# Attention and experts in one program block, padding rows copied from DRAM, with the reordering that goes with it

### What is the reference?

```python
# retention attention, 8 heads, key width 16, value width 32
q, k, v, g = x @ wq, x @ wk * KEY_DIM ** -0.5, x @ wv, x @ wg       # then by heads
qr, kr = q * cos + rotate_every_two(q) * sin, k * cos + rotate_every_two(k) * sin
qk = einsum('bhik,bhjk->bhij', qr, kr) * decay_mask                 # causal
qk = qk / clip(abs(qk.sum(-1, keepdims=True)), 1.0, None)
out = einsum('bhij,bhjd->bihd', qk, vr)
out = out * rsqrt(mean(out * out, -1, keepdims=True) + EPS)
x = layernorm(x + (silu(g) * out) @ wo)
# mixture of 8 experts, the two best of each token
probs = softmax(h @ router_weight.T)                                # h is x by tokens
top_v, top_i = top_k(probs, 2); top_v /= top_v.sum(-1, keepdims=True)
y = sum over the two of w * (silu(h @ gate.T) * (h @ up.T)) @ down.T
x = layernorm(x + y)
```

### What was edited?

Both blocks become one: each engine runs its attention program and goes straight on to its expert program. The expert buffers lie over attention buffers (cos, sin, wide, s32, gateT, og, gated) and over the same PSUM banks. Padding rows are copied from the input in DRAM, 10 by ScalarE's queue and 18 by SyncE's, as soon as the last counts are placed, ahead of the table. The summed queries and keys have three buffers; their transposes and ScalarE's reading of them come after the values and the squares. Scatters of the first two batches go two a step in place of four; the last batch but one has its prefix sums in another bank, earlier. In the experts, the scaling moves from ScalarE to VectorE, and GpSimd computes no shift.

Without lines that only change in indentation or in names:

```diff
 # attention
-    qk_tok = [... for i in range(2)]
+    qk_tok = [... for i in range(3)]           # users index it by n % 3
 # TensorE, step n
-                if ahead:
-                    transpose_qk(n + 2)
                 if main:
                     values(n)
                 if ahead:
+                    transpose_qk(n + 2)
                     project_v(n + 2)
+                batch = batch_at(n, 2)
+                if batch is late_batch:            # routers[-2]
+                    batch.prefix(pe, ps_s[3], ident)
                 if not odd:
                     project_logits(n)
-                batch = batch_at(n, 2)
-                if batch:
+                if batch and batch is not late_batch:
                     pe.wait_ge(lg_read, tail(n)[2] + 1)
                     batch.prefix(pe, ps_t, ident)
 # ScalarE, step n
-                if ahead:
-                    upper_qk(n + 2)
                 if main:
                     square(n)
                 if ahead:
+                    upper_qk(n + 2)
                     read_v(n + 2)
 # GpSimd, step n
                     pool.wait_ge(rope_done, 2 * (n + 3))
-                    wait(pool, kv_done, n + 1)
-                    pool.tensor_tensor(qk_tok[n % 2]..., rot_a[:], rot_b[:], ALU.add)
+                    wait(pool, kv_done, n)
+                    pool.tensor_tensor(qk_tok[(n + 2) % 3]..., rot_a[:], rot_b[:], ALU.add)
...
-                for lag in range(3, 7):
+                for lag in range(3, 11):
                     batch = batch_at(n, lag)
-                    if batch and 4 * (lag - 3) < batch.n:
-                        batch.scatter(pool, 4 * (lag - 3), 4 * (lag - 2))
+                    if batch:
+                        each = 2 if batch.last <= NCH // 2 else 4
+                        if each * (lag - 3) < batch.n:
+                            batch.scatter(pool, each * (lag - 3), each * (lag - 2))
 # VectorE, after the steps
             routers[-1].place(dve, ps_t)
+            dve.wait_ge(placed, 2 * len(BATCHES))
+            dve.tensor_copy(T["pad_row"][:], T["count"][:]).then_inc(T["pad_known"], 1)
             routers[-1].weights(dve)
             routers[-1].row(dve)
 # experts: SyncE
-            sp.wait_ge(table_chain, 1)
+            sp.wait_ge(T["pad_known"], 1)
...
-                sp.dma_start(T["scratch"][ds(r, P), :], T["pad"][:]).then_inc(padded, 16)
+                sp.dma_start(T["scratch"][ds(r, P), :], args["pad"]).then_inc(padded, 16)
             sp.wait_ge(table_loaded, 16)
             sp.wait_ge(padded, 16 * (NCLASS + 1))
             sp.wait_ge(T["scattered"], 16 * NCH)
+            sp.wait_ge(T["wide_split"], 4)
 # experts: ScalarE
-            act.wait_ge(table_chain, TABLE_LINKS)
-            act.dma_start(table[:]..., table_i[0:TILES, :]).then_inc(table_loaded, 16)
+            act.wait_ge(T["pad_known"], 1)
...
-                act.dma_start(T["scratch"][ds(r, P), :], T["pad"][:]).then_inc(padded, 16)
+                act.dma_start(T["scratch"][ds(r, P), :], args["pad"]).then_inc(padded, 16)
+            act.wait_ge(table_chain, TABLE_LINKS)
+            act.dma_start(table[:]..., table_i[0:TILES, :]).then_inc(table_loaded, 16)
...
-                if s % 4 == 2 and 0 <= (s - 10) // 4 < QUADS:
-                    normalise((s - 10) // 4)
 # experts: GpSimd
                 pool.tensor_tensor(ln_r[i][:], ln_v[i][:], T["minus_half"][:], ALU.pow).then_inc(ln_r_done, 1)
-                pool.wait_ge(ln_r_done, 2 * q + 1)
-                pool.tensor_tensor(ln_shift[i][:], ln_mv[i][:, :, 0], ln_r[i][:], ALU.mult).then_inc(ln_r_done, 1)
 # experts: VectorE
+            def normalise(q):
+                dve.wait_ge(ln_r_done, q + 1)
+                if q >= YO:
+                    dve.wait_ge(stored[(q - YO) % HX], 64 * ((q - YO) // HX + 1))
+                for c in range(4):
+                    dve.tensor_scalar(yo[q % YO][:, c, :], z[q % 2][:, c, :], ln_mv[q % 2][:, c, 0:1],
+                                      ln_r[q % 2][:, c:c + 1], ALU.subtract, ALU.mult).then_inc(y_done, 1)
...
+                if s % 4 == 1 and 0 <= (s - 9) // 4 < QUADS:
+                    normalise((s - 9) // 4)
 # build
-            attention(nc, own, sb, ps, sem, args, T)
-        with ExitStack() as own:
-            experts(nc, *pool_of(own), sem, args, T)
+            first, banks = attention(nc, own, sb, ps, sem, args, T)
+            second = experts(nc, sb, banks, sem, args, T)
+            with nc.Block() as block:              # each engine: first[i](engine), then second[i](engine)
+                ...
```

More of the change, by code:

```diff
@@ L397, in attention @@
     k32 = [sb(f"k32_{i}", [P, 2, P], F32) for i in range(2)]
-    s32 = [[sb(f"s32_{i}_{g}", [P, 4 * P], F32) for g in range(4)] for i in range(2)]
+    s32 = T["s32"] = [[sb(f"s32_{i}_{g}", [P, 4 * P], F32) for g in range(4)] for i in range(2)]
     state = [sb(f"state{i}", [P, PV], F32) for i in range(4)]
@@ L402, in attention @@
     o_sq = [sb(f"o_sq{i}", [P, 4 * P], F32) for i in range(2)]
-    og = [sb(f"og{i}", [P, 4 * P], F32) for i in range(PAIRS)]
+    og = T["og"] = [sb(f"og{i}", [P, 4 * P], F32) for i in range(PAIRS)]
     stats = [sb(f"stats{i}", [P, 4, 2 * H], F32) for i in range(2)]
@@ L407, in attention @@
     rms_wide = [sb(f"rms_wide{i}", [P, 4 * P], F32) for i in range(2)]
-    gated = [sb(f"gated{i}", [P, 4 * P], F32) for i in range(2)]
+    gated = T["gated"] = [sb(f"gated{i}", [P, 4 * P], F32) for i in range(2)]
     resid = sb("resid", [P, 4, D], F32)
@@ L474, in states_by @@
         return (POS - 1) * (m // POS) + m % POS
[L476 to L563, removed]
@@ new lines, in sync_program, with body @@
+    def sync_program(sp):
+        def body(n):
+            if within(n + 3, NPAIR):
+                j = (n + 1) % 2
+                wait(sp, xhi_done, n + 2)
+                wait(sp, xlo_done, n + 2)
+                sp.dma_start(xT[j][:], args["xT"][:, ds((n + 3) * 2 * P, 2 * P)]).then_inc(xT_loaded[j], 16)
+            if n == -1:
+                sp.dma_start(T["wide"][:], args["gu"]).then_inc(T["wide_loaded"], 16)
+                sp.dma_start(T["down"][:], args["dp"]).then_inc(T["down_loaded"], 16)
+            if within(n, NPAIR) and n % 2 == 1:
+                g = n // 2
+                wait(sp, ln_chain, LN_LINKS * (g - 2) + 1)
+                sp.dma_start(x_tok[g % 2][:],
+                             args["x"][ds(g * GT, GT), :].rearrange("(c p) d -> p c d", p=P)
+                             ).then_inc(x_tok_loaded[g % 2], 16)
+        steps(body)
@@ new lines, in tensor_program, with three_pass, project_qk, project_v @@
+    def tensor_program(pe):
+        def three_pass(out, w_hi, w_lo, x_hi, x_lo, first=True, last=True):
+            pe.matmul(out, w_hi, x_hi, start=first, stop=False)
+            pe.matmul(out, w_hi, x_lo, start=False, stop=False)
+            return pe.matmul(out, w_lo, x_hi, start=False, stop=last)
+        def project_qk(n):
+            i = n % 2
+            pe.wait_ge(xhi_done, n + 1)
+            pe.wait_ge(xlo_done, n + 1)
+            wait(pe, qk_read, 4 * n)
+            for c in range(2):
+                x = slice(c * P, (c + 1) * P)
+                mm = three_pass(ps_qk[:, c * 2 * D:(c + 1) * 2 * D], xT_hi[i][:, x], xT_lo[i][:, x],
+                                T["wall_hi"][:, 0:2 * D], T["wall_lo"][:, 0:2 * D])
+            mm.then_inc(qk_proj, 1)
+        def project_v(n):
+            i = n % 2
+            wait(pe, gate_read, n)
+            wait(pe, kv_read, n - 1)
+            for c in range(2):
+                x = slice(c * P, (c + 1) * P)
+                mm = three_pass(ps_vg[:, c * V:(c + 1) * V], xT_hi[i][:, x], xT_lo[i][:, x],
+                                T["wall_hi"][:, 2 * D:2 * D + V], T["wall_lo"][:, 2 * D:2 * D + V])
+            mm.then_inc(v_proj, 1)
+        def project_gate(n):
+            i = n % 2
+            pe.wait_ge(v_read, n + 1)
+            for k in range(2):
+                w = slice(2 * D + V + k * P, 2 * D + V + (k + 1) * P)
+                mm = three_pass(ps_vg[:, k * 2 * P:(k + 1) * 2 * P], T["wall_hi"][:, w], T["wall_lo"][:, w],
+                                xT_hi[i][:], xT_lo[i][:])
+            mm.then_inc(gate_proj, 1)
+        def update(n):
+            wait(pe, gate_read, min(n + 2, NPAIR))
+            if within(n, NPAIR):
+                k = qk_tok[n % 3]
@@ L564, in scores @@
                 for c in range(2):
                     for g in range(4):
-                        rows = slice(32 * g, 32 * g + 32)
[L567 to L583, removed]
-                for c in range(2):
[L585 to L603, removed]
@@ L1003 @@
-TABLE_LINKS = 17
-HX, YO = 9, 3
-def experts(nc, sb, ps, sem, args, T):
+                        mm = pe.matmul(ps_vg[32 * g:32 * g + 32, c * PV:(c + 1) * PV],
+                                       k[:, c, D + 32 * g:D + 32 * g + 32], v32[n % PAIRS][:, c, g, :],
```

(301 more changed lines are left out.)

895 lines of the change are left out of this document (343 added, 552 removed).

### What does the profiler show before the change?

One profiled execution on the slowest core, in us unless ns is written; L12 is line 12 of the kernel. 1 busy time (PEld: TensorE's weight loads), 2 busy tenths in 40 slices (PEclk: granted clock), 3 DMA queues, 4 the chain that ended last, 5 costly groups with the idle time before them and its releaser, 6 DMA issues. The chain is left out here.

```text
span 685.3 us, 17032 instructions
## 1 busy us (share of the span) xinstructions
PE 528.3 (77%) x6014; PEld 458.9 (67%) x6014; DVE 442.7 (65%) x1494; ACT 285.6 (42%) x658; POOL 271.7 (40%) x320
## 2 busy tenths in 40 slices
PE   0888989999898697988968888661079999999930
PEld 0777778787677575866857666551079998989820
DVE  2368768877886845778758297654137877777730
ACT  2444335434525434335444252120036766666640
POOL 2123221212113534112363210375304777777773
PEclk9999999999999989999999899855569999999985
DMA  4210001010100101000111000011642222221100
GB/s 132 103 32 18 25 9 33 27 32 9 33 25 25 40 25 48 25 9 25 48 42 32 10 17 17 18 43 40 143 94 65 72 74 80 65 76 51 32 18 0
DMA packets 36801, 29.29 MB, mean 43 GB/s; under 512 B 5948, under 2 KB 34119, under 8 KB 36464
## 3 DMA queue, kind: packets, MB, share of 16 engines
q1 hardware_dynamic: 29616, 18.73, 9.7%
q0 software_dynamic: 4992, 8.54, 3.9%
q10 hardware_dynamic: 2112, 0.95, 0.7%
HBM read 17.70 MB, written 12.31 MB: 44 GB/s over the span
## 5 line engine op out<-in xcount | busy, mean ns | idle before, releaser
L807 POOL TENSOR_TENSOR qk_tok<-rot_a,rot_b 128x512 f32<-128x512 f32 x32 | 40.5, 1267 | 191.8 <-PE ps_vg L556 139.3
L1196 POOL DMA_INDIRECT out_y<-yo,hx x92 | 90.7, 986 | 33.1 <-issue 32.8
L926 DVE TENSOR_TENSOR s<-ps_s,consts 128x512 f32<-128x512 f32 x128 | 83.2, 682 | 0.7 <-PE ps_s L567 0.7
L723 ACT ACTIVATE q_par<-ps_qk,consts 128x256 f32<-128x256 f32 x64 | 26.8, 471 | 133.5 <-PE ps_qk L575 133.5
L292 POOL DMA_INDIRECT scratch<-h,row x64 | 62.9, 983 | 30.6 <-issue 18.3
L1242 DVE SCALAR_TENSOR_TENSOR a_sb<-g_sb,hx,ps_gu 128x128 f32<-128x128 f32 x184 | 55.3, 342 | 29.9 <-ACT g_sb L1167 29.9
L1091 PE MATMUL ps_gu<-wide_hi,hT_hi 128*128 x184 | 60.6, 329 | 1.6 <-DVE hT_lo L1232 1.6
L1112 PE MATMUL ps_y<-down,aT 128*128 x368 | 50.4, 280 | 10.8 <-ACT aT L1172 10.3
L819 POOL TENSOR_TENSOR ln_r<-ln_v,minus_half 128x4 f32<-128x4 f32 x16 | 16.5, 1033 | 102.8 <-DVE ln_v L173 102.8
L575 PE MATMUL ps_qk<-consts,qk_tok 128*128 128x128 f32 x128 | 23.9, 315 | 42.5 <-POOL qk_tok L807 42.5
L943 DVE TENSOR_TENSOR gated<-og,ps_t 128x512 f32<-128x512 f32 x30 | 20.6, 688 | 55.1 <-PE ps_t L621 55.1
(11 more groups left out here) (166 smaller groups left out, 1486.3 us busy)
## 6 DMA issues: line engine op xcount, KB each, us to landing
hx<-scratch SPq DMA_DIRECT2D x92, 66.0 KB, 1.9
xT<-in_xT SPq DMA_DIRECT2D x32, 128.0 KB, 2.7
x_tok<-in_x SPq DMA_DIRECT2D x16, 256.0 KB, 2.8
out_y<-yo,hx POOLq DMA_INDIRECT x92, 2.3
wide<-in_gu SPq DMA_DIRECT2D x1, 1024.0 KB, 5.0
down<-in_dp SPq DMA_DIRECT2D x1, 1024.0 KB, 7.0
scratch<-h,row POOLq DMA_INDIRECT x64, 2.3
scratch<-pad SPq DMA_DIRECT2D x15, 66.0 KB
```

The costliest lines, as they stand in the source:

```text
L807: pool.tensor_tensor(qk_tok[n % 2][:].rearrange("p c d -> p (c d)"), rot_a[:], rot_b[:], ALU.add).then_inc(qktok_done, 1)
L926: dve.tensor_tensor(s32[(n + 1) % 2][g][:].rearrange("p (r i) -> p r i", i=P), ps_s[g][:].rearrange("p (r i) -> p r i", i=P), causal_mask, ...
L1196: pool.indirect_dma_start(args["out"], bass.IndirectOffsetOnAxis(ap=hx[q % HX][:, c, D + 2:D + 3].bitcast(I32), axis=0), yo[q % YO][:, c, ...
```

### What were the times without the change?

| | before |
|---|---|
| time of the profiled execution, its span | 687.09 us, 685.3 us |
| mean granted TensorE clock | 0.91 of full speed |
| busy: PE, DVE, ACT, POOL | 528.3, 442.7, 285.6, 271.7 us |
| PE busy in 100 to 200 us, 200 to 300, 300 to 400 (attention) | 91.6, 82.8, 85.0 us |
| PE busy, granted clock, in 480 to 500 us (between the blocks) | 0.35 us, 0.50 |
| PE, DVE, ACT, POOL busy in 520 to 600 us (experts) | 75.8, 61.5, 54.0, 59.1 us |
| DVE a_sb L1242, 128x128, in the experts | x184, 342 ns |

### Did it help?

Change in run time: -9.0%.

The changed kernel takes 625.9 us (median of 4 runs, 622.6 to 626.4) against 687.1 us: a ratio of 0.910, 95% interval 0.907 to 0.913.

A forecast was written before the change was run, and what follows sets the result against it. The prediction took TensorE's waits for summed queries and keys to limit the attention, the block boundary the stretch between, and GpSimd the experts; gains of 29, 9 and 4 us sum to 42 us, giving 645 us, range 630 to 662 us.

The forecast's parts named there:

- The direction and the place: Whole kernel: faster by over 0.2% at 0.94, most of it from TensorE's 42.5 us wait for summed queries and keys.
- The cost of the later read: Attention: ScalarE reading transposes before the values' read holds the gate projection back 0.4 us in each of 32 steps.
- I take 42.5 less 13, about 29 us: Attention: the 42.5 us wait for the sums goes, less 13 us for the later read, gaining about 29 us.
- The reason given for the wait: Attention: GpSimd's sums wait for TensorE's update to release the buffer, 42.5 us in all; a third buffer frees them.
- Between the stages: Between attention and experts: without the block boundary's 5.7 us and with earlier pads, the first quad's load comes 9 us earlier.
- The experts: Experts: GpSimd is full; dropping its shift, 6 us over 23 quads, gains 4 us.
- 122.5 us in 120: Experts: GpSimd's stores, roots and shifts with their gaps take 122.5 us over 120 us, so GpSimd is full.
- VectorE at about 6.5 us a quad: Experts: four more instructions a quad, up to 0.34 us each, take VectorE to about 6.5 us of a 6.74 us quad.
- The rival: Experts: VectorE waiting for GpSimd's root and stores costs 2 us a quad, 46 us, ending near 690 us; slower: 0.05.

### Why the forecast had the direction and the stages right and the attention too small

The main cause of the measured gain is the attention, 44 of 61 us: with its three edits alone (third buffer for the summed queries and keys, transposes behind the values, scatters two a step) the kernel took 639.5 us, ratio 0.936. They take away TensorE's waits for the summed queries and keys (42.5 us before, 4.2 with the three edits) and with them the half clock that followed the long ones (30.7 us before, none with the three edits).

**The direction and the place.** That the attention would gain most, through TensorE's wait for the summed queries and keys (42.5 us), held: the wait fell to 3.4 us.

**The cost of the later read.** It was put at 13 us, as ScalarE reads the transposes ahead of the values. TensorE's wait for that read rose from 7.7 to 22.4 us, by 14.7. Held. The new order had a second cost that was not foreseen: the product with the state now comes too early for VectorE's decay of it, and TensorE waits 4.0 us for that, where it waited nothing before.

**The step that failed: "I take 42.5 less 13, about 29 us".** The attention gained 45.4 us in the trace. The sum priced a wait by its idle time and put the clock at nothing. But behind most of the long waits TensorE then worked on at a granted clock of 0.50: 30.7 us in seven stretches before, 0 after the change. That the clock costs time by itself was shown by filling the nine long waits with spare matmuls, which makes no sum ready earlier: 673.6 us in place of 685.4, ratio 0.983 (0.979 to 0.988), about 12 us. In its trace the attention was 15.0 us shorter than in that of the kernel before. The step lengths of the kernel before give 13 us: 12.2 us from the transposes behind a long wait to the next where the clock did not fall, 13.7 to 15.0 us where it did.

In the traces, TensorE's idle time in the attention fell by 24.8 us: 39.1 for the sums and 4.2 for the first layernorm's rows, less 14 for the later read and 4.0 for the state. That is less than the 29 of the forecast. The other 20.6 us are busy time (336.3 to 315.7 us for the same stretch), of which the clock explains some 15; the remaining 6 us were not traced. The trace of before had the sign: PE busy 82.8 us at a clock of 0.93 in 200 to 300 us.

**The reason given for the wait was only half of it.** "GpSimd may write them only when TensorE's own update has released the buffer" holds for some twenty waits of 0.4 us; with the buffer alone a plain step became 0.4 us shorter. The nine long ones, 29.4 of 42.5 us, came from in-order queues: four behind four scatters on GpSimd, five behind the routing that VectorE does ahead of the rotation. Against 42.5 us of wait before, the third buffer alone left 35.9 us of the wait and gained 15 us (ratio 0.978); the order alone gained 24 us (0.965) with 13.0 us of wait left; both gained 34 us (0.950); scatters two a step, which the forecast did not speak of at all, took the last four long waits: 651.2 to 639.5 us. The forecast's wait went in full because the change has all three.

**Between the stages.** Forecast 9 us, measured 9.0 (92.9 to 83.9 us from the last transposes of the attention to the first of the experts). But 2.7 of them came with the attention's edits already, and the single block with the earlier pads brought 6.3, so that the number agrees is in part luck. The scatters issue without the gap of 5.7 us; the last to arrive are the pads of SyncE's queue.

**The experts.** Forecast 4 us, measured 9.4 (176.2 to 166.8 us). That GpSimd was the limit held: from 550 us on, with its stores running, a quad took 6.74 us, and GpSimd waited for no engine. (The forecast's 122.5 us in 120 counts in one wait of 4.9 us for VectorE at the start; without it GpSimd is still full.) The term was too small because of its last step, VectorE at about 6.5 us a quad. The four scalings take 1.11 us together, 0.28 each and not 0.34, and VectorE is busy 38.1 of 40 us at 6.3 us a quad, some 6.0 us. So VectorE did not become the limit; TensorE did, busy 39.3 of those 40 us. What TensorE had lost before was 10.3 us in 18 waits ahead of the down projection, for ScalarE's copy of its input; ScalarE made that copy behind the four scalings, 1.65 us, which waited for GpSimd's shift. After the change 1.6 us of it are left. The shift's removal and the scaling's move to VectorE were not tried apart, so which of them frees TensorE stays open.

**The rival.** VectorE waiting for GpSimd's root stood for 46 us. The wait exists, but it is 4.7 us in three waits, the longest 2.61 us ahead of one of the last scalings; between 480 and 580 us there is none.

The range, 630 to 662 us, was too narrow on the lower side for a sum in which the clock was missing and the experts' term was half of what it came to.

### What carries over to other kernels?

Price a wait of TensorE by its idle time and by what the granted clock shows behind it; where the clock is 0.50 in a busy stretch, removing the wait gives both back. A total of waits hides two kinds: list them one by one, as the releaser of a 4.4 us wait may be late for a reason (an in-order queue full of other work) that an extra buffer does not touch. Moving a consumer behind independent work of about 2 us covered 2 us of such lateness here whatever its cause (waits of 4.4 us became 2.4), and halving the lump of scatters ahead of the producer covered the rest.

### What did the runs show of the hardware?

- Waits of 1.5 to 4.4 us on TensorE were followed by half clock in some cases and not in others: before, after seven of the nine waits of 1.4 us or more between 20 and 400 us; two of them (1.47 and 2.42 us, in steps 5 and 21) were followed by half clock before and by none with the third buffer. A clock term has a spread of its own.
- Padding copied from DRAM to DRAM is not cheaper to issue: 0.71 us each on both queues (12.74 us for 18, 7.14 for 10), against 0.52 and 0.50 us from SBUF (7.29 and 7.03 us for 14). Whether the source or the scatters running beside them cause it was not tried.
- VectorE's decay of the state (L900, a tensor_scalar of 128x66) took 1.02 us where GpSimd's sum was running and 0.25 us 1.5 us later. It ended at 308.81 us and the sum at 308.75. The Trainium skill ("SBUF — State Buffer", section "SBUF: two separate sides") states that VectorE, in a mode that uses two ports, and GpSimd share a port pair as an exclusive lock, the later one waiting out the other. The times of this trace agree. Not every VectorE instruction is held up: its product of 128x128 with a PSUM input (L879) took 0.34 us beside the sum and 0.34 us without it.
